# Two FFNs taken tile by tile, and the last group of an attention finished in two halves

## The diff under test

- Both FFNs: x is still taken in two halves, but their quantising operations alternate on VectorE, and rounding takes its magnitude from ScalarE. h is taken tile by tile (four tiles, two in the last FFN), in pairs whose chains alternate on VectorE. Rounding is all on VectorE; GpSimd makes the last product of every tile but the last. Down products, residual additions and the statistics of the next layernorm go tile by tile.
- First attention: the last group takes its 8 steps query tile by query tile. The row sums, the products with V, the output products, the addition to `x` and the statistics of that group are made in two halves of two query tiles, with the first half's products in front of the last tiles' transposes. The last V projection moves from step 7 to step 1 of that group. The load of the FP4 weights waits for an earlier event.
- The filler transposes (`keep_warm`) ahead of the down products and between them, in both FFNs, are left out.

Lines that declare buffers and semaphores, and most lines that only leave, are left out.

```diff
@@ -146,7 +156,7 @@
         EARLY_V = 4
         def V0(n):
-            v = W1[:, 16 * WIN + n * S:16 * WIN + (n + 1) * S] if n < EARLY_V else gat[:, 0, :]
+            v = W1[:, 16 * WIN + n * S:16 * WIN + (n + 1) * S] if n < EARLY_V else gat[:, n // 7, :]
             return v.rearrange("p (k m) -> p k m", k=4)
         LOW = (low_bits[:, 0, :], low_bits[:, 1, :])
@@ -154,6 +164,7 @@
         SINP = (gat[:, 3, :], kcs[:, 1, :])
         HIGH = (scr[:, 5, :], gat[:, 1, :])
         OT = gat[:, 2, :]
+        OT_LAST, RS_LAST = cosT[:, :], qcos[:, :]
         PP = scr[:, 0:4, :]
         RS = scr[:, 4, :]
...
+        def ln_tiles(e, src, tiles):
+            for t in tiles:
+                last = e.bn_stats(st[:, t, :], src[:, t, :])
+            return last
         def ln_stats(e, ch, l, src, tiles):
-            for t in range(tiles):
-                last = e.bn_stats(st[:, t, :], src[:, t, :])
-            last.then_inc(s_st, 1)
+            if l not in (2, 4):
+                ln_tiles(e, src, range(tiles)).then_inc(s_st, 1)
             e.wait_ge(s_st, l + 1)
...
+        DOWN_BANK = (1, 1, 0, 4)
+        def f_tile(r, k):
+            return TB * r + k
...
+        def h_product(k):
+            return PS[:, 4 + k % 2, 0:I4]
+        def h_magnitude(k):
+            return PS[:, 2 + k % 2, 0:I4]
+        def on_pool(r, k):
+            return k < FT[r] - 1
+        def pool_tiles(r, k):
+            return (FT[0] - 1) * r + k + 1
         def fp4_pe(e, r):
...
+            def product(k, half):
+                e.wait_ge(s_fxT, 2 * r + k // nt + 1)
+                if k >= 2:
+                    e.wait_ge((s_hr, s_hx)[half], f_tile(r, k) - 1)
+                e.matmul(PS[:, (2, 4)[half] + k % 2, 0:I4], xT[:, k * P:(k + 1) * P], wgu[:, half * I4:(half + 1) * I4],
+                         start=True, stop=True).then_inc((s_ga, s_up)[half], 1)
+            def h_t(k):
+                i = f_tile(r, k)
+                if on_pool(r, k):
+                    e.wait_ge(s_qhp, pool_tiles(r, k))
+                else:
+                    e.wait_ge(s_qhd, r + 1)
+                at(e, s_hqT, i - 1)
+                for c in range(3):
+                    last = e.transpose(PS[:, 6 + k % 2, c * P:(c + 1) * P], h_buffer(f_hq4, k)[:, c * P:(c + 1) * P], ident[:, :])
+                last.then_inc(s_tph, 1)
+            def down(k):
+                e.wait_ge(s_hqT, f_tile(r, k) + 1)
+                bank = DOWN_BANK[k] if r == 0 else 1 - k
+                cols = k * P if r == 0 and k == 1 else 0
+                for c in range(3):
+                    last = e.matmul(PS[:, bank, cols:cols + D], f_hT[:, k // 2, k % 2, c, :], wd[:, c, :],
+                                    start=(c == 0), stop=(c == 2), skip_group_check=True)
                 last.then_inc(s_dn, 1)
             keep_warm(e, 6, WARM_QUANT[r])
-            for p in range(2):
-                gate_up(p)
-            keep_warm(e, 6, WARM_H[r])
-            for p in range(2):
-                down(p)
...
+            x_t(0)
+            keep_warm(e, 6, WARM_COPY - 1)
+            product(0, 0)
+            product(0, 1)
+            if r == 0:
+                product(1, 0)
+                product(1, 1)
+                x_t(1)
+                for k in range(2, FT[r]):
+                    product(k, 1)
+                    product(k, 0)
+                    h_t(k - 2)
+                down(0)
+                down(1)
+                h_t(2)
+                h_t(3)
+                down(2)
+                down(3)
+            else:
+                x_t(1)
+                product(1, 0)
+                product(1, 1)
+                h_t(0)
+                down(0)
+                h_t(1)
+                down(1)
...
+            def silu(k):
+                e.wait_ge(s_ga, f_tile(r, k) + 1)
+                e.activation(h_buffer(f_sg4, k), PS[:, 2 + k % 2, 0:I4], ACT.Silu).then_inc(s_sg, 1)
+            def magnitude(k):
+                e.wait_ge(s_hx, f_tile(r, k) + 1)
+                e.activation(h_magnitude(k), h_buffer(q_xs, k), ACT.Abs, scale=2.0 ** 22 - 2.0).then_inc(s_ha, 1)
...
+            def h_t(k):
+                e.wait_ge(s_tph, f_tile(r, k) + 1)
+                e.activation(f_hT[:, k // 2, k % 2, :, :].rearrange("p c m -> p (c m)"), PS[:, 6 + k % 2, 0:I4P], ACT.Copy).then_inc(s_hqT, 1)
+            x_magnitude(0)
+            x_magnitude(1)
+            x_t(0)
+            silu(0)
             if r == 0:
+                silu(1)
+                x_t(1)
+                magnitude(0)
+                magnitude(1)
+                silu(2)
+                h_t(0)
+                silu(3)
+                h_t(1)
+                magnitude(2)
+                magnitude(3)
+                h_t(2)
+                h_t(3)
                 ln_table(e, 4)
+            else:
+                x_t(1)
+                silu(1)
...
+            def x_sum(p):
+                xs, mag, t = x_pair(r, p)[1]
+                e.wait_ge(s_xx, 2 * r + p + 1)
+                e.wait_ge(s_xa, 2 * r + p + 1)
+                return ch.put(e.scalar_tensor_tensor(t, mag, CLAMP, xs, ALU.max, ALU.add))
+            def x_round(p, total):
+                xs, mag, t = x_pair(r, p)[1]
+                ch.till(total)
+                return ch.put(e.scalar_tensor_tensor(xs, mag, CLAMP, t, ALU.max, ALU.subtract))
+            def x_done(p, rounded):
+                v, (xs, mag, t), (sc, ri) = x_pair(r, p)
+                ch.till(rounded)
+                e.tensor_tensor(blocks(v), blocks(xs), bc(sc, sc.shape[-1]), ALU.mult).then_inc(s_qx, 1)
+            def h_prod(k):
+                i = f_tile(r, k)
+                e.wait_ge(s_sg, i + 1)
+                e.wait_ge(s_up, i + 1)
+                e.tensor_tensor(h_product(k), h_buffer(f_sg4, k), h_product(k), ALU.mult).then_inc(s_hm, 1)
...
+            def h_round(k):
+                e.wait_ge(s_hx, f_tile(r, k) + 1)
+                e.wait_ge(s_ha, f_tile(r, k) + 1)
+                xs, t = h_buffer(q_xs, k), h_buffer(q_m, k)
+                ch.till(ch.put(e.scalar_tensor_tensor(t, h_magnitude(k), CLAMP, xs, ALU.max, ALU.add)))
+                dst = xs if on_pool(r, k) else h_product(k)
+                e.scalar_tensor_tensor(dst, h_magnitude(k), CLAMP, t, ALU.max, ALU.subtract).then_inc(s_hr, 1)
+                if not on_pool(r, k):
+                    e.wait_ge(s_hr, f_tile(r, k) + 1)
+                    e.tensor_tensor(blocks(h_buffer(f_hq4, k)[:, 0:I4]), blocks(h_product(k)), bc(h_scales(k)[0], NB4), ALU.mult)\
+                        .then_inc(s_qhd, 1)
+            def residual(k0, k1):
+                e.wait_ge(s_dn, f_tile(r, k1))
+                bank = DOWN_BANK[k0] if r == 0 else 1 - k0
+                xv = src_x[:, k0:k1, :].rearrange("p t d -> p (t d)")
+                return e.scalar_tensor_tensor(xv, PS[:, bank, 0:(k1 - k0) * D], 0.5, xv, ALU.mult, ALU.add)
...
+            ln_stats(e, ch, l, src_x, FT[r])
             wait_stage(e, l)
+            x_apply(0)
+            x_apply(1)
+            max0 = x_max(0)
+            max1 = x_max(1)
+            clamp0 = x_clamp(0, max0)
+            clamp1 = x_clamp(1, max1)
+            inverse0 = x_inverse(0, clamp0)
+            x_scaled(0, inverse0)
+            inverse1 = x_inverse(1, clamp1)
+            x_scaled(1, inverse1)
+            total0 = x_sum(0)
+            total1 = x_sum(1)
+            rounded0 = x_round(0, total0)
+            rounded1 = x_round(1, total1)
+            x_done(0, rounded0)
+            x_done(1, rounded1)
+            for k in range(0, FT[r], 2):
+                h_prod(k)
+                maxima = h_max(k)
+                h_prod(k + 1)
+                clamped = h_clamp(k, maxima)
+                maxima = h_max(k + 1)
+                inverse = h_inverse(k, clamped)
+                h_scaled(k, inverse)
+                clamped = h_clamp(k + 1, maxima)
+                inverse = h_inverse(k + 1, clamped)
+                h_scaled(k + 1, inverse)
+                h_round(k)
+                h_round(k + 1)
             if r == 0:
-                e.memset(f_hq[:, :, :, I4:I4P], 0.0)
-            for p in range(2):
-                ln_apply(e, src_x, range(nt * p, nt * p + nt))
-                e.wait_ge(s_xn, XN_BEFORE[l] + nt * (p + 1))
-                ch(scale("x", p))
...
-                    last.then_inc(s_qh[1], 1)
-            for p in range(2):
-                e.wait_ge(s_dn, 2 * r + p + 1)
-                xv = src_x[:, nt * p:nt * p + nt, :].rearrange("p t d -> p (t d)")
-                last = e.scalar_tensor_tensor(xv, PS[:, 1 - p, 0:nt * D], 0.5, xv, ALU.mult, ALU.add)
-                if r == 0:
-                    ch(last)
-                else:
-                    last.then_inc(s_fin, 1)
+                added = ch.put(residual(0, 2))
+                ch.till(added)
+                ln_tiles(e, x, range(0, 2))
+                for k in (2, 3):
+                    added = ch.put(residual(k, k + 1))
```

(229 more changed lines are left out.)

134 lines of the change are left out of this document (31 added, 103 removed).

## What the kernel has to compute

```python
def fp4_quant_dequant(x):                      # blocks of 16 along the last dim
    xb = x.reshape(shape[:-1] + (shape[-1] // 16, 16))
    scale = jnp.maximum(jnp.max(jnp.abs(xb), axis=-1, keepdims=True) / 6.0, 1e-12)
    xn = xb / scale
    idx = jnp.searchsorted(_MID, jnp.abs(xn))
    return (_GRID[idx] * jnp.sign(xn) * scale).reshape(shape)   # 0 .5 1 1.5 2 3 4 6

def fp4_linear(x, w): return einsum('bsk,nk->bsn', fp4_quant_dequant(x), fp4_quant_dequant(w))
def L1_ffn(x): return fp4_linear(silu(fp4_linear(x, w_gate)) * fp4_linear(x, w_up), w_down)

x = L0_attn_x                                  # (4, 512, 128) f32
x = x + 0.5 * L0_ffn(_layernorm(x))            # 32 experts, 128 -> 512 -> 128
x = x + L0_attn(_layernorm(x))                 # 16 heads of 64, rope, distance bias
x = x + 0.5 * L0_ffn(_layernorm(x))
x = x + 0.5 * L1_ffn(_layernorm(x))            # 128 -> 352 -> 128, FP4
x = x + L1_attn(_layernorm(x))                 # 16 heads of 8, causal
x = x + 0.5 * L1_ffn(_layernorm(x))            # FP4 again
```

## Baseline

| what | value |
|---|---|
| median of 3 runs | 322.65 us (321.9 to 355.58) |
| the profiled execution: its time | 325.15 us |
| its span on the slowest core | 323.4 us (cores 318.7 to 323.4) |
| PE busy | 284.1 us (88%) |
| DVE busy | 208.4 us (64%) |
| ACT busy | 192.3 us (59%) |
| POOL busy | 71.7 us (22%) |
| chain that ended last | PE 61%, DVE 13%, DMA 11%, SPq 6%, issue 4%, ACT 3% |

### One profiled run, no edit

The page is one execution under the profiler, slowest core; times in us unless marked ns, Lnnn a source line. Parts: engine busy times, 40 slices in busy tenths (PEclk is TensorE's granted clock), DMA queues, the critical chain, the costliest instruction groups (busy, mean ns, idle before and its releaser), DMA issues.

```text
span 323.4 us, 6549 instructions; the slowest of 8 cores (318.7 to 323.4 us)
## 1 busy us (share of the span) xinstructions
PE 284.1 (88%) x2349; PEld 198.5 (61%) x2349; DVE 208.4 (64%) x626; ACT 192.3 (59%) x426; POOL 71.7 (22%) x78
## 2 busy tenths in 40 slices
PE   4854778699979999999999998999989898998875
PEld 1621346574555756666675775848869767765754
DVE  3492373248777868586754434884798579777594
ACT  4530793248697877969697773400522557999511
POOL 6000000006553534525250110000005214300012
PEclk9995558789999999999999999999999999999999
DMA  7999999700784929697789999940200000000000
GB/s 169 315 329 348 330 330 314 255 1 27 152 151 85 172 70 205 159 223 144 183 164 311 286 337 343 343 171 4 83 1 2 0 1 2 0 2 2 2 2 16
DMA packets 14614, 48.80 MB, mean 151 GB/s; under 512 B 2198, under 2 KB 4566, under 8 KB 10486
## 3 DMA queue, kind: packets, MB, share of 16 engines
q1 hardware_dynamic: 14390, 48.26, 53.0%
q10 hardware_dynamic: 192, 0.12, 0.3%
HBM read 37.23 MB, written 0.13 MB: 116 GB/s over the span
## 4 chain that ended last, share of the span: by engine, by line
PE 61%; DVE 13%; DMA 11%; SPq 6%; issue 4%; ACT 3%; POOL 1%; POOLq 0%; DVEq 0%; ACTq 0%
DMA W<-in_w 11%; PE PS L893 11%; PE PS L910 9%; PE PS L269 5%; SPq L1408 5%; PE PS L845 4%; PE PS L846 4%; PE PS L866 4%; PE PS L940 3%; PE PS L316 3%; PE PS L299 2%; PE PS L839 2%; SPq L1404 2%; PE PS L1025 2%; PE PS L873 2%
## 5 line engine op out<-in xcount | busy, mean ns | idle before, releaser
L1049 ACT ACTIVATE scr<-SS,nmax 128x512 f32<-128x512 f32 (+1 forms) x96 | 65.6, 684 | 10.4 <-DVE nmax L1180 10.3
L893 PE MATMUL PS<-ident,scr 128*128 128x128 f32 x352 | 55.2, 276 | 1.4 <-ACT scr L1049 0.6
L893 PEld LDWEIGHTS PS<-ident,scr 128*128 128x128 f32 x352 | 41.1, 140 | 24.1 <-issue 17.5
L269 PE MATMUL PS<-ident 128*128 128x128 f32 x344 | 47.5, 290 | 3.2 <-DVEq L219 1.6
L269 PEld LDWEIGHTS PS<-ident 128*128 128x128 f32 x344 | 44.5, 203 | 6.6 <-DVEq L219 2.1
L1180 DVE CUSTOM_DVE_ANT_0 SS<-PS,W 128x512 f32<-128x512 f32 x64 | 43.4, 678 | 0.9 <-PE PS L839 0.7
L1160 DVE RECIPROCAL rsum<-sums 128x1 f32<-128x1 f32 x96 | 15.4, 162 | 28.9 <-PE PS L846 15.4
L299 PE MATMUL PS<-W,mTm 128*8 128x256 f32 x256 | 17.8, 425 | 9.3 <-DMA W<-in_w 8.5
L316 PE MATMUL PS<-W,hTm 128*8 128x128 f32 x512 | 19.9, 316 | 6.3 <-DMA W<-in_w 5.9
L803 ACT ACTIVATE PT_odd<-PS 128x512 f32<-128x512 f32 x32 | 18.9, 591 | 8.6 <-PE PS L893 8.6
L803 ACT ACTIVATE PT_even<-PS 128x512 f32<-128x512 f32 x32 | 18.9, 590 | 8.6 <-PE PS L893 8.6
(11 more groups left out here) (242 smaller groups left out, 550.1 us busy)
## 6 DMA issues: line engine op xcount, KB each, us to landing
W<-in_w SPq DMA_DIRECT2D x32, 1024.0 KB, 16.1
KH_odd<-gat SPq DMA_DIRECT2D x16, 128.0 KB, 3.2
KL_odd<-low_bits SPq DMA_DIRECT2D x16, 128.0 KB, 3.8
wqkv<-in_wqkv SPq DMA_DIRECT2D x1, 1536.0 KB, 39.0
KH_even<-gat SPq DMA_DIRECT2D x12, 128.0 KB, 3.2
KL_even<-low_bits SPq DMA_DIRECT2D x12, 128.0 KB, 4.0
QS_odd<-scr SPq DMA_DIRECT2D x8, 128.0 KB, 4.1
QS_odd<-low_bits SPq DMA_DIRECT2D x8, 128.0 KB, 4.2
```

What stands on the lines that cost most here:

```text
L269: e.matmul(PS[:, bank, 0:P], ident[:, :], ident[:, :], start=True, stop=True)
L893: last = e.transpose(PS[:, 2 + u % 2, k * P:(k + 1) * P], PP[:, u % 4, k * P:(k + 1) * P], ident[:, :])
L1049: e.activation(PP[:, u % 4, 0:wd_], scaled(U)[:, 0:wd_], ACT.Exp, bias=nmax[:, u % 4:u % 4 + 1], scale=-1.0, accum_out=sums[:, u % 4:u % 4 ...
```

## Expected

The prediction took a serial chain, not a busy engine, to set the end where the change acts. Terms of -0.8, -0.8 and +0.7 us sum to -0.9; with 0.6 us for the clock: 322.3 us, 8 in 10 between 318.5 and 326.5.

## Timing with the edit

Change in run time: +2.5%.

The kernel after the change took 330.66 us (median of 4 runs, 330.23 to 331.17), the kernel before 322.76 us beside it. The ratio is 1.0254, with a 95% interval of 1.0227 to 1.0281: the change costs about 8 us.

The account below looks back on a forecast made before the run.

Parts of the forecast that it names:

- 0.6 us in its sum: FFNs without filler: half a chain of transposes and down products at a lower clock, estimated to add 0.6 us.
- the unlikely other side: Clock falls in both FFNs; transposes, down products, next attention's first projections take twice their time: about 4 us more, 326.3 us.
- First attention, forecast -0.8 us: End of first attention: TensorE's work reordered, not reduced; add (0.69 us) and statistics (0.87 us) halved behind the last product: -0.8 us.
- First FFN, forecast -0.8 us: First FFN: earlier h start, chains side by side and shorter tail, against added rounding and a TensorE wait: -0.8 us together.
- its terms for this stage: First FFN: h 0.4 us sooner, rounding +2.4, TensorE's turn +1, side-by-side chains save 1.4, tail 5.2 to 2.6 us.
- the tail behind the last tile: First FFN, from last quantised tile to last statistics: falls from 5.2 to about 2.6 us.
- The stop forecast ahead of tiles 2 and 3: First FFN: TensorE's turn for tiles 2 and 3 waits for rounding of tiles 0 and 1, adding about 1 us.
- Last FFN, forecast +0.7 us: Last FFN (the prediction's second): x tiles done nearly together, SiLU wait, VectorE takes rounding, end stays in series: +0.7 us.
- The other ground: Last FFN: VectorE waits with the second h product for its SiLU and takes over 1 us of rounding; part of +0.7 us.
- a gain of 0.9 us: Whole kernel: the three terms for first attention, first FFN and second FFN sum to -0.9 us, before 0.6 us for the clock.

## Looking back

### Why the prediction was wrong

The forecast was 322.3 us, within 318.5 to 326.5; the kernel took 330.66 us against 322.76 us before. Stage times below are medians of the eight cores, and "with the clock held" means with filler in both FFNs. The forecast for each part, and what it was:

**The clock, where the prediction failed.** The main cause of the slowdown is that the change left out the filler transposes that kept TensorE busy in both FFNs, and the granted clock fell from 1.0 to 0.50 (2.4 to 1.2 GHz). The prediction gave it 0.6 us in its sum, for transposes and down products of half a chain at the lower clock, and put the full effect, 4 us, into the unlikely other side. With the filler put back, the changed kernel took 327.5 us; its first FFN was shorter by 2.64 us, the second attention by 0.66 and the last FFN by 2.02: 5.3 of the 7.5 us that the stages had grown by. With the filler taken out of the kernel before, and nothing else changed, its FFNs were longer by 2.05 and 2.13 us and the kernel by 1.1% (0.3 to 1.9%). The mechanism was named and its size was not: the clock was down not for half of one chain, but for all of what stands last in it. The transposes and the down products at the end of the last FFN run in series, and a down product took 1.65 us instead of 0.94. On four of the eight cores the half clock even reached the next stage, the second attention: on one of them (core 2), eight filler products took 3.78 us, and the copy of the transposed x began 3.86 us after the root of the layernorm's variance; with the change in the FFNs alone and the filler kept, these were 2.05 and 2.03 us. These four cores took 51.59 to 52.09 us for the stage, the other four 50.24 to 50.26.

That the clock falls when TensorE is left with little work agrees with the Trainium skill, "TensorE: Matmul & The Clock Gate", section "What's actually happening": the gated clock is the default state, and activity releases it. By that rule the trace's 0.50 is the idle level, and the filler back at 1.00 shows the same from the other side.

**First attention, forecast -0.8 us, was +1.1 us.** The prediction held that TensorE's work is only reordered, at no cost, and that the add to x and the layernorm statistics behind it (0.69 and 0.87 us) are a tail that is halved. With this part of the change alone (324.58 and 324.87 us), the first attention grew from 134.52 to 134.98 us and the expert stage after it from 28.77 to 29.38. Two steps failed. The first was to count the halved statistics as a tail that goes away. Before, all four statistics ran on VectorE after the barrier between the stages, while TensorE was busy for 1.99 us with products that don't need them, so they were hidden; with two of them ahead of the barrier, it comes 1.09 us behind the output products instead of 0.83. And the output products gained nothing by halving. Before, the first half ran while VectorE scaled the second; now TensorE does it earlier and then waits 0.53 us for the scaling. From the end of the last product with V to the end of the output products it is 1.23 us in both kernels (core 1). The second was to put the new order at nothing: on core 1 the second product with V ends 131.9 us after the root of the attention's layernorm, before it was 130.9 us. Some 0.7 us of this 1.0 us is the first half of the output products, with the wait ahead of it, which now stands in front of that point (from 191.12 to 191.83 us of the changed kernel's span); where the rest comes from was not separated.

In the stage behind, the fixed start work of TensorE (1.99 us of products, then filler) starts at the barrier, which is now only 0.45 us ahead of the root of the variance where it was 1.35 us ahead. So the transposes of x come 2.04 us behind the root (core 0) where they came 1.14 us behind it, 2.49 us behind the barrier in both. What was finished early waits for TensorE. The second attention starts in the same way and was 0.36 us longer with the clock held; the prediction had nothing for either stage.

**First FFN, forecast -0.8 us, was -0.17 us with the clock held.** The direction held, the size didn't. The prediction let VectorE work on h 0.4 us sooner and then longer, and let the tail behind the last tile shrink by 2.6 us; its terms for this stage, as given, sum to -1.0 and not to -0.8 us. With the FFNs' part of the change alone and the filler kept (325.85 us), core 4, h starts 8.28 us after the layernorm's root (8.47 before, core 0; 0.2 us sooner and not 0.4), the last tile is quantised at 21.87 us (19.79 before), and the last statistics end 2.83 us behind it (5.19 before). So VectorE pays 2.1 us where the terms gave 1.6, and the short tail gives 2.4 us back: the shape forecast, with almost nothing left over. The stop forecast ahead of tiles 2 and 3, about 1 us, is there: VectorE stood idle for 0.52 and 0.66 us.

**Last FFN, forecast +0.7 us, was +0.86 us with the clock held.** The size was right, in part by luck, since only one of its grounds was. The second tile's transposes wait behind the first tile's down product (3.66 us from the last quantised tile to the end, 2.74 before), and that is the whole loss. The other ground, that VectorE would take longer, was wrong: the last tile was quantised 13.57 us after the root, 13.65 before.

In sum, with the clock held the stages cost 2.1 us (1.07 in the attention's part, 1.05 in the FFNs' part), where a gain of 0.9 us was forecast, and the clock costs 5.3 us on top, where 0.6 us was forecast. The 2.1 us with 0.6 us for the clock would have been about 325.5 us, inside the range, so it is the clock that put the time outside. The whole kernel's ratio with all of the change and the filler, 1.0124 (1.0060 to 1.0187), stands for 4.0 us and not 2.1: its slowest core was mostly one of a pair at a low clock. In runs without such a pair that kernel took 324.58 us (one run) and the kernel before 322.1 us (median of eight), which is 2.5 us.

### What to carry to other kernels

Before a list of filler work is dropped or spread over a new order, look at the granted clock in stretches of a few microseconds and at what stands behind: in the busy time filler looks like waste, and here its absence cost 5.3 of 7.5 us. Halving a tail pays only for what really stood in it: ask first whether the piece was hidden behind the next stage's own start. Where two halves go to one engine in a fixed order and end close together, the transposes of the last half may be better ahead of the product of the first; no run here tried that.

### What the runs showed of the hardware

The clock's fall is not the same on every core. In the second expert stage of the changed kernel, cores 4 and 5 took 31.04 us and the six others 29.37 to 29.38: on core 4 the stage's first products took 2.97 us for 1.99. In the profiled executions with the new order of the attention 5 cores of 24 showed this, in the three without it none of 24. TensorE had stood idle for 0.53 and 1.08 us just before it; that these two short waits bring it about was only argued, and they are not enough by themselves, since the other cores of that execution had the same two waits and kept 1.99 us.

A third level of the clock was seen, for a long stretch and in a pair of cores. Here is core 4 of the changed kernel with filler, in the second attention:

```profile
255.00:260.00 5.00, 5.00 (x23) 3.60 (x23) 3.41 (x10) 2.70 (x6) 0.29 (x1) 1.00 0.00 0
...
270.00:280.00 10.00, 9.97 (x86) 8.06 (x85) 7.42 (x33) 7.69 (x25) 2.46 (x2) 0.81 0.00 0
...
290.00:300.00 10.00, 9.15 (x89) 6.89 (x90) 6.19 (x28) 7.72 (x24) 1.23 (x2) 0.81 0.01 3
```

The stage took 53.31 us there and 53.29 us on core 5, and 50.25 us on cores 6 and 7 of the same die. The Trainium skill, "TensorE: Matmul & The Clock Gate", section "Seeing it yourself", gives 13/16 of the clock (0.81) for a limiter that acts on a whole die; the level agrees with this trace, the reach does not, since here two cores of a die of four were held and the other two ran at full clock.

A pair of cores with a mean granted clock of 0.94 or less was there in 5 of 13 runs of the kernel before, in 4 of 4 with the attention's part of the change, in 9 of 11 with the FFNs' part and filler and in 4 of 5 of the changed kernel with filler. Why it came more often there stays open.
